# Second layer's projections as a pipeline of single tiles

## The diff under test

`phase_project` is written anew. There is no loop on the chip: 48 steps are written out, and in each step each engine does its functions for single tiles, function f for tile `step - lag`, with lags from 0 to 13. Buffers that held four tiles hold eight (`RING`). The hn pass, its transposes, its copies and its sum of squares are gone: the light part's first product is formed from xn together with v (`w1l` stands behind `wqkv1`), and the row factor, from the variance, is applied with the bias by `hidden`. The bias of v is gone from v and goes through `wproj` into `brow`. The q and k weights are multiplied into one and `weigh` takes k alone. The mid part is the upper half of the bits of the rest, read in place. Square roots, gelu and powers are taken once a group. The zeros of the shift and the flag for unsafe weights are made at the start of this stage. xn is stored in place of hn, and the gathered rows get their factor inside the attention.

In the diff, lines of the old `phase_project` are left out.

```diff
+def phase_project(nc, T, NT):
+    NH = HEADS
+    NH2 = 2 * NH
+    G = GROUP
+    RING = 2 * G
+    NG, S_ = NT // G, NT * P // 2
+    LAST_LAG = 16
...
+        xn, xT = sb("xn", [P, RING, C]), sb("xT", [P, G, CC, P])
+        qk, sq = sb("qk", [P, RING, 2 * C]), sb("sq", [P, RING, 2 * C])
+        hi, low = sb("hi", [P, G, 2 * C], BF16), sb("low", [P, G, 2 * C], BF16)
+        partsT = [sb(f"partsT{k}", [P, 2, QK_PARTS, CC, N4], BF16) for k in range(2)]
+        zb, gl, gT = sb("zb", [P, RING, P]), sb("gl", [P, RING, P]), sb("gT", [P, G, P])
+        xb, junk = sb("xb", [P, RING, C]), sb("junk", [P, 2, C])
+        st, mv = sb("st", [P, RING, 6]), sb("mv", [P, RING, 2])
+        powers, roots, u = sb("powers", [P, 2, 2, G]), sb("roots", [P, 2, 2, G]), sb("u", [P, G])
+        ms, rms, eps = sb("ms", [P, 2, G, NH2]), sb("rms", [P, 2, G, NH2]), sb("eps", [P, 1])
+        prod, wrow, brow, bvb = sb("prod", [P, D]), sb("wrow", [P, C]), sb("brow", [P, C]), sb("bvb", [P, CC, P])
+        identb, zeros, bound = sb("identb", [P, P], BF16), sb("zeros", [QK_PARTS * NH2, S_], BF16), sb("bound", [P, 1])
...
+        vz, lb = (c.enter_context(nc.psum_tensor("p_" + n, [P, 512], F32)) for n in ("vz", "lb"))
...
+        def after(eng, event, n):
+            if n > 0:
+                eng.wait_ge(event, n)
+        def mid(t):
+            return sq[:, t % RING, :].bitcast(BF16).rearrange("p (c k) -> p c k", k=2)[:, :, 1]
+            def store_parts(g):
+                b, at = g // (NG // 2), g % (NG // 2) * N4
+                for which in range(2):
+                    sp.wait_ge(parts_copied, 2 * G * (g + 1) - 1 + which)
                     for part in range(QK_PARTS):
...
         @blk.tensor
+            def turn(t):
+                pe.wait_ge(xn_ready, t + 1)
+                after(pe, xT_copied, t)
                 for ch in range(CC):
+                    last = pe.transpose(tpx[:, ch, :], xn[:, t % RING, ch * P:(ch + 1) * P], T["ident"][:, :])
+                last.then_inc(turned, 1)
+            def project(t):
+                pe.wait_ge(xT_copied, t + 1)
+                after(pe, biased, t - 1)
                 for ch in range(CC):
...
+                    last = pe.matmul(qkb[t % 2][:, :], xT[:, t % G, ch, :], T["wqkv1"][:, ch, 0:2 * C], start=ch == 0, stop=ch == CC - 1)
+                last.then_inc(qk_ready, 1)
+                after(pe, zb_ready, t)
+                after(pe, v_kept, t)
                 for ch in range(CC):
+                    last = pe.matmul(vz[:, 0:C + P], xT[:, t % G, ch, :], T["wqkv1"][:, ch, 2 * C:3 * C + P], start=ch == 0, stop=ch == CC - 1)
+                last.then_inc(vz_ready, 1)
+            def turn_hidden(t):
+                pe.wait_ge(gelu_done, t // G + 1)
+                after(pe, g_copied, t)
+                pe.transpose(tpg[:, 0, :], gl[:, t % RING, :], T["ident"][:, :]).then_inc(g_turned, 1)
+            def light(t):
+                pe.wait_ge(g_copied, t + 1)
+                after(pe, x_added, t)
+                pe.matmul(lb[:, 0:C], gT[:, t % G, :], T["w2l"][:, :], start=True, stop=True).then_inc(light_ready, 1)
+            def turn_parts(t):
+                pe.wait_ge(low_ready, t + 1)
+                for which in range(2):
+                    after(pe, parts_copied, 2 * t - 1 + which)
+                    for part, src in enumerate((hi[:, t % G, :], mid(t), low[:, t % G, :])):
                         for m in range(CC):
+                            at = which * C + m * P
+                            last = pe.transpose(tb[which][:, part, m, :], src[:, at:at + P], identb[:, :])
+                    last.then_inc(parts_turned, 1)
+            pe.wait_ge(bias_spread, CC)
...
+            for step in range(NT + LAST_LAG):
+                for f, lag in ((project, 5), (turn_parts, 13), (turn_hidden, 11), (light, 12), (turn, 4)):
+                    if 0 <= step - lag < NT:
+                        f(step - lag)
...
         @blk.scalar
+            def square(t):
+                act.wait_ge(biased, t + 1)
+                after(act, low_ready, t - RING + 1)
+                after(act, parts_turned, 2 * (t - RING + 1))
+                act.activation(sq[:, t % RING, :], qk[:, t % RING, :], ACT.Square).then_inc(squared, 1)
+            def keep_v(t):
+                act.wait_ge(vz_ready, t + 1)
+                act.wait_ge(zb_ready, t + 1)
+                act.copy(T["v"][:, t, :], vz[:, 0:C]).then_inc(v_kept, 1)
+            def root(g):
+                act.wait_ge(ms_ready, G * (g + 1))
+                after(act, normed, G * (g - 1))
+                act.activation(rms[:, g % 2, :, :], ms[:, g % 2, :, :], ACT.Sqrt, scale=1.0 / D, bias=eps[:, 0:1]).then_inc(rms_ready, 1)
+            def gelu(g):
+                act.wait_ge(zb_ready, G * (g + 1))
+                after(act, g_turned, G * (g - 1))
+                at = g % 2 * G
+                act.activation(gl[:, at:at + G, :], zb[:, at:at + G, :], ACT.Gelu).then_inc(gelu_done, 1)
+            def high(t):
+                act.wait_ge(weighed, t + 1)
+                after(act, rest_ready, t - G + 1)
+                after(act, parts_turned, 2 * (t - G + 1))
+                act.copy(hi[:, t % G, :], qk[:, t % RING, :]).then_inc(high_ready, 1)
...
+            for step in range(NT + LAST_LAG):
+                if step % G == G - 1 and 0 <= (step - 11) // G < NG:
+                    root((step - 11) // G)
+                    gelu((step - 11) // G)
+                for f, lag in ((square, 6), (keep_v, 6), (high, 12), (copy_hidden, 11), (copy_parts, 13), (copy_turn, 4)):
+                    if 0 <= step - lag < NT:
+                        f(step - lag)
...
         @blk.gpsimd
+            def weigh(t):
+                pool.wait_ge(normed, t + 1)
+                pool.tensor_tensor(qk[:, t % RING, C:2 * C], qk[:, t % RING, C:2 * C], wrow[:, :], ALU.mult).then_inc(weighed, 1)
...
+            def lowest(t):
+                pool.wait_ge(rest_ready, t + 1)
+                after(pool, parts_turned, 2 * (t - G + 1))
+                pool.tensor_tensor(low[:, t % G, :], sq[:, t % RING, :], mid(t), ALU.subtract).then_inc(low_ready, 1)
...
+            for step in range(NT + LAST_LAG):
+                if step % G == 0 and 0 <= step // G - 1 < NG:
+                    power(step // G - 1)
+                for f, lag in ((lowest, 13), (weigh, 11), (bias, 10)):
+                    if 0 <= step - lag < NT:
+                        f(step - lag)
...
         @blk.vector
+            def stats(t):
+                dve.bn_stats(st[:, t % RING, :], T["x"][:, t, :]).then_inc(o.sem, o.one())
+            def spread(g):
+                at = g % 2 * G
+                dve.wait_ge(o.sem, o.n)
+                for t in range(at, at + G):
                     dve.bn_aggr(mv[:, t, :], st[:, t, :]).then_inc(o.sem, o.one())
...
+            def normalise(t):
+                g, at = t // G, t % RING
+                dve.wait_ge(pow_ready, g + 1)
+                after(dve, turned, t - RING + 1)
+                if g >= 2 and t % G == 0:
+                    dve.wait_ge(xn_out[g % 2], g // 2 * 16)
+                dve.tensor_scalar(xn[:, at, :], T["x"][:, t, :], mv[:, at, 0:1], roots[:, g % 2, 0, t % G:t % G + 1], ALU.subtract, ALU.mult).then_inc(xn_ready, 1)
+            def score(t):
+                dve.wait_ge(xn_ready, t + 1)
+                dve.wait_ge(o.sem, o.n)
+                dve.tensor_tensor_reduce(junk[:, t % 2, :], xn[:, t % RING, :], T["routing"][:, :], 1.0, 0.0, ALU.mult, ALU.add, T["score"][:, t:t + 1]).then_inc(o.sem, o.one())
+            def bias(t):
+                dve.wait_ge(qk_ready, t + 1)
+                after(dve, high_ready, t - RING + 1)
+                after(dve, rest_ready, t - RING + 1)
+                dve.tensor_tensor(qk[:, t % RING, :], qkb[t % 2][:, :], T["bqkv1"][:, 0:2 * C], ALU.add).then_inc(biased, 1)
+            def hidden(t):
+                g = t // G
+                dve.wait_ge(vz_ready, t + 1)
+                after(dve, gelu_done, g - 1)
+                dve.scalar_tensor_tensor(zb[:, t % RING, :], vz[:, C:C + P], roots[:, g % 2, 1, t % G:t % G + 1], T["b1l"][:, :], ALU.mult, ALU.add).then_inc(zb_ready, 1)
...
+            def invert(g):
+                dve.wait_ge(rms_ready, g + 1)
+                dve.reciprocal(rms[:, g % 2, :, :], rms[:, g % 2, :, :]).then_inc(o.sem, o.one())
+                dve.wait_ge(o.sem, o.n)
+            def norm(t):
+                g = t // G
+                dve.wait_ge(squared, t + 1)
+                v = qk[:, t % RING, :].rearrange("p (h d) -> p h d", d=D)
+                dve.tensor_tensor(v, v, rms[:, g % 2, t % G, :].unsqueeze(2).to_broadcast([P, NH2, D]), ALU.mult).then_inc(normed, 1)
+            def rest(t):
+                dve.wait_ge(high_ready, t + 1)
+                dve.wait_ge(weighed, t + 1)
+                dve.wait_ge(ms_ready, t + 1)
```

(138 more changed lines are left out.)

296 lines of the change are left out of this document (64 added, 232 removed).

## What the kernel has to compute

```python
x = layernorm(x)                                  # xn in the kernel
# attention
qkv = x @ W_qkv + b_qkv                           # 256 -> 768, 16 heads of 16
q, k = _rmsnorm(q, qn_w), _rmsnorm(k, kn_w)       # rsqrt(mean(q*q over the head) + 1e-6) * weight
attn = softmax(q @ k.T * D ** -0.5) @ v
out = attn @ W_proj + b_proj
# feed-forward: a light part for all rows, a heavy one for 256 rows chosen by score
s = einsum('bnd,d->bn', x, routing_token)
h = x / norm(x) * 256 ** 0.5 * gamma              # hn in the kernel, for the light and the heavy part
light_out = gelu(h @ w1_l.T + b1_l) @ w2_l.T + b2_l
routed = take(x, top_k(coor_descent(s)))          # its hn rows are gathered
```

## The kernel as it stood

| what | value |
|---|---|
| time, median of 3 (lowest to highest) | 2349.61 us (2349.18 to 2350.59) |
| the profiled execution: its time, its span | 2351.77 us, 2350.0 us |
| busy over the span: PE, DVE, ACT, POOL | 2048.0, 1018.7, 1441.6, 371.1 us |
| granted TensorE clock over the span | 0.939 |
| mean of one in the loop of the projections: DVE v with bias (L1257), rest (L1282) | 424, 956 ns |
| the same: ACT high (L1108), mid (L1112) | 614, 618 ns |

### One profiled run, no edit

One profiled execution on the slowest core, in us unless ns is written; L12 is line 12 of the kernel. 1 busy time (PEld: TensorE's weight loads), 2 busy tenths in 40 slices (PEclk: granted clock), 3 DMA queues, 4 the chain that ended last, 5 costly groups with the idle time before them and its releaser, 6 DMA issues. The chain is left out here.

```text
span 2350.0 us, 33452 instructions
## 1 busy us (share of the span) xinstructions
PE 2048.0 (87%) x10267; PEld 897.5 (38%) x10267; DVE 1018.7 (43%) x2359; ACT 1441.6 (61%) x2079; POOL 371.1 (16%) x407
## 2 busy tenths in 40 slices
PE   2886998989989994756648999999999999999998
PEld 1454555546555552434432222222222222222237
DVE  8566686686687665676751233214100000000002
ACT  2332323333233223555548999999999999999972
POOL 5111033033033034453520000000100000000000
PEclk8897999999999997778778999999999999999999
DMA  5100000000000000212121110011100010000104
GB/s 185 63 0 1 1 0 0 0 0 0 0 0 0 0 1 0 83 51 89 45 98 40 28 28 19 24 28 28 46 18 24 27 27 27 27 23 18 27 1 152
DMA packets 58921, 72.28 MB, mean 31 GB/s; under 512 B 12670, under 2 KB 50344, under 8 KB 58856
## 3 DMA queue, kind: packets, MB, share of 16 engines
q1 hardware_dynamic: 52584, 67.48, 9.3%
q10 hardware_dynamic: 5696, 2.38, 0.4%
q0 software_dynamic: 576, 1.57, 0.2%
HBM read 45.31 MB, written 26.08 MB: 30 GB/s over the span
## 5 line engine op out<-in xcount | busy, mean ns | idle before, releaser
L1592 ACT ACTIVATE s_e<-s_sc 128x1024 f32<-128x1024 f32 (+1 forms) x1056 | 980.2, 1003 | 53.8 <-PE s_sc L1623 46.4
L1623 PE MATMUL s_sc<-s_q,s_k 99*128 99x512 bf16 x2048 | 536.7, 383 | 26.2 <-DMA s_q<-softmax_shift 24.3
L1635 PE MATMUL s_ob<-s_e,s_v 128*32 128x512 f32 x4096 | 547.1, 606 | 0.1
L1623 PEld LDWEIGHTS s_sc<-s_q,s_k 99*128 99x128 bf16 x2048 | 158.5, 98 | 535.0 <-ACT s_e L1592 392.6
L1747 DVE COPY s_o<-s_ob 128x512 f32<-128x512 f32 x32 | 22.1, 691 | 675.1 <-PE s_ob L1635 675.1
L1635 PEld LDWEIGHTS s_ob<-s_e,s_v 128*32 128x32 f32 x4096 | 80.7, 108 | 218.3 <-ACT s_e L1592 129.8
L730 ACT ACTIVATE m_th<-m_mm,t_bg 128x512 f32<-128x512 f32 (+1 forms) x48 | 33.0, 687 | 144.0 <-PE m_mm L654 144.0
L1065 PE MATMUL p_tb<-p_identb,p_parts 128*128 128x128 bf16 x384 | 36.2, 260 | 93.1 <-POOL p_parts L1175 90.3
L720 ACT ACTIVATE m_tf<-m_mm 128x352 f32<-128x352 f32 x64 | 29.7, 463 | 129.4 <-PE m_mm L621 129.3
L1980 POOL DMA_INDIRECT x_rows<-o_routed,t_slot_row x4 | 3.9, 982 | 615.3 <-DVE o_routed L2048 615.3
L645 PE MATMUL m_out<-t_wdq,m_hqT 128*128 128x256 f32 (+1 forms) x384 | 97.3, 396 | 1.1 <-ACT m_hqT L677 1.1
(11 more groups left out here) (306 smaller groups left out, 2831.3 us busy)
## 6 DMA issues: line engine op xcount, KB each, us to landing
qk_parts<-p_partsT SPq DMA_DIRECT2D x48, 256.0 KB, 2.7
s_q<-qk_parts SPq DMA_DIRECT2D x192, 64.0 KB
s_k<-qk_parts SPq DMA_DIRECT2D x192, 64.0 KB
t_x<-in_L_attn_x SPq DMA_DIRECT2D x8, 512.0 KB, 3.8
hn_rows<-t_hn SPq DMA_DIRECT2D x8, 512.0 KB, 3.8
x_rows<-t_x SPq DMA_DIRECT2D x8, 512.0 KB, 4.6
t_v<-x_rows SPq DMA_DIRECT2D x8, 512.0 KB, 7.5
out<-t_v SPq DMA_DIRECT2D x16, 256.0 KB, 2.3
```

The lines of the kernel that those rows point to most:

```text
L1592: act.activation(ex_of(s)[:, 0:n], sc[s % BANKS_][:, 0:n], ACT.Exp, scale=D ** -0.5).then_inc(S["exp_done"].sem, 1)
L1623: last = pe.matmul(sc[s % BANKS_][:, j * 512:(j + 1) * 512], ks[h][:, kt * P:(kt + 1) * P], qs[h][:, qc * 512:(qc + 1) * 512], start=True, ...
L1635: last = pe.matmul(ob[h][32 * qc:32 * qc + 32, :], vh[h][:, kt, :], ex_of(s)[:, j * 512:(j + 1) * 512], start=kt == 0, stop=kt == KT - 1)
```

## Timing with the edit

Change in run time: -2.7%.

| what | before | after |
|---|---|---|
| time, median (lowest to highest), same chip | 2350.10 us (2349.18 to 2351.80) | 2285.91 us (2285.01 to 2286.67) |
| ratio, with its 95% interval | | 0.9731 (0.9717 to 0.9746) |
| the profiled execution: its time, its span | 2351.77 us, 2350.0 us | 2286.34 us, 2284.6 us |
| granted TensorE clock over the span | 0.939 | 0.959 |
| projections stage, from the first layer's last GpSimd pass to the first load of the heads | 339.2 us | 274.3 us |

The kernel is 64.2 us faster. All of it lies in the rewritten stage: 339.2 - 274.3 = 64.9 us of the two traces. The prediction said 2322 us, with 2293 as the lower end of its range, so the change is worth more than twice the 27 us that were foreseen.

A forecast was written before the change was run, and what follows sets the result against it. A chain through the engines was to bound each group: 24 + 7.5 + 2.8 = 34.3 us, 28 us less over eight groups; about 5 more from zeros and flag, 6 lost to filling and draining, leaving 27: 2322 us, range 2293 to 2346.

The forecast's parts named there:

- a chain through the engines: Where the change acts, no engine is full; a group of four tiles takes 37.8 us, with VectorE the fullest.
- The wait of VectorE's rest for ScalarE's high: In each step VectorE's rest waits for square, copy of v and high on ScalarE: 1.9 us a tile, 7.5 a group.
- The inversion behind the table load: Once a group VectorE's inversion waits for a table load of 1283 ns and the late ScalarE: 2.8 us.
- The zeros and the flag: Between the zero memset and the load of the heads, about 5 of 5.8 us go, as both are made earlier.
- VectorE at 24 us a group: VectorE's work in a group of four tiles falls from 27.4 to 24 us, with fewer small passes.
- waits as fixed terms: VectorE's waits per group, 7.5 us for high and 2.8 us for the inversion, were added to its 24 us of work.
- filling and draining: At the ends of the 13-step pipeline: perhaps 6 us more than the old prologue.
- The rival for a slower end: TensorE granted half its clock throughout fills the step: group 39 us, kernel about 2355 us; slower was given 0.11.

## Looking back

### Why the prediction had the direction right and the size wrong

**The main cause.** The change rewrote the order of the second layer's projections and took passes out of them: a second normalisation (hn) with its transposes, copies and sum of squares, a scaling of the mean squares, a cast of the middle part, half a weighing, and the bias of v. The passes made the gain. The kernel before in its old loop, with the passes taken out alone, ran in 2302.22 us, 48.0 less than before; the new order with the old passes kept ran in 2337.99, 12.3 less, some 5 of them from zeros that are written earlier; both together, 64.2 less. A group of four tiles went from 37.8 us to 32.2 with fewer passes, to 37.3 with the new order alone and to 30.7 with both. Which pass gave how much was not separated, and the run of the passes alone leaves out the row factor, which the change applies in a VectorE pass of 338 ns a tile. The passes left several engines of one chain: ScalarE lost, by its rows before, the copy of hT (379 ns a tile), the sum of squares (412 and 186) and the cast of mid (618), against a copy of v gained (369); VectorE lost the hn pass (826), the bias of v (424) and the scaling (322), against the new pass that adds the bias of the light part's hidden values (338). Rows of before, over seven groups, that stand nowhere above:

```profile
L1112 ACT CAST p_parts<-p_sq 128x512 bf16<-128x512 f32 x28 | 17.3, 618 | 11.8 <-DVE p_sq L1282 11.0
L1093 ACT ACTIVATE p_squares<-p_xn 128x256 bf16<-128x256 f32 x28 | 11.5, 412 | 9.9 <-DVE p_xn L1224 9.9
L1087 ACT COPY p_hT<-p_tp 128x256 f32<-128x256 f32 x28 | 10.6, 379 | 0.0
```

```profile
L1266 DVE TENSOR_SCALAR p_ms<-p_ms 128x32 f32<-128x32 f32 x28 | 9.0, 322 | 1.0
```

**What held.** The prediction took the group for a chain through the engines and not for a full engine, and it is: with both parts of the change TensorE and VectorE are busy some 21 of 30.7 us each. The wait of VectorE's rest for ScalarE's high was put at 1.9 us a tile and measured 1.84. That is close in part by luck: the square, the copy of v and high, which the prediction named for it, come to 1.61 us at most (626, 370 and 614 ns), and the rest stood for a late ScalarE without a row. The inversion behind the table load was put at 2.8 us a group and measured 2.35. The zeros and the flag were put at 5 us and gave 5.0 (14.8 us between the last copy of parts and the load of the heads before, 9.8 after).

**The step that failed most: VectorE at 24 us a group.** Measured were 21.13, so 2.9 us a group and 23 over eight. The prediction took the hn pass and the bias of v (826 and 424 ns a tile) off the busy time of before and added some 250 for the bias of the hidden values: 27.4 - 4 x 1.0 = 23.4. It counted fewer small passes on top, and wrote 24 without a row for the difference, so the other savings stood at less than nothing. Two of them had rows before: the scaling (322 ns a tile, 1.3 us a group) and the inversion (four of 350 ns a group, now one of 953). A second part lies in what such a sum counts, as consecutive VectorE instructions overlap in the profile. The norm starts at 1037.45 and lasts 0.69 us, the mean square starts at 1038.05. Busy time counts the overlap once, a sum of rows twice. The rows of before sum to 203.0 us over seven groups, 29.0 a group, where the busy time is 27.4; those of the group after sum to 24.1, where it is 21.13. So 3.4 us a group were put as saved; rows against rows give 4.9, and busy against busy 6.3, as the new order sets more passes directly behind each other.

**The second: waits as fixed terms.** They were put at 7.5 + 2.8 = 10.3 us a group and came to 9.5 of idle time, 0.8 less, some 6 us over eight. Their mean was near, but they are no constants. In one group the four waits for high were 1.30, 1.58, 2.81 and 1.22 us. In a late group, where the statistics have run out, VectorE works 18.23 us instead of 21.13, and the group is as long, 30.60 against 30.66: the four waits grew from 6.9 us to 8.7, and it idled more elsewhere. Step by step the two groups are alike: 10.62, 7.79, 6.10 and 6.15 us, and 10.62, 7.79, 6.10 and 6.09. A second ring closes the short steps there: TensorE's products and transposes, ScalarE's copies of hidden and parts, the copy of xT, and the next products, 6.10 us where nothing else holds it up. Busy time and waits of one engine add up to the step by definition, but they don't say what sets it.

**The third: filling and draining.** Put at 6 us more than before, without a row. With the groups and the zeros taken off, the stage came out about 3 us shorter instead of 6 longer, a difference of 9. With 23 and 6 that is 38, the distance between the 27 us predicted and the 65 of the traces.

**The rival for a slower end**, TensorE at half its clock throughout, did not come. The granted clock rose from 0.76 in the loop before to 0.94. A small piece of it is there: after the table loads TensorE stood in two long waits, one of 2.54 us for the copy of v and one of 2.43 for the light sum, and then it was granted 0.52, the lower of its two levels (1.2 GHz), for one tile's products. These two neighbouring windows of the kernel after show it (the clock is the third number from the end):

```profile
1017.14:1027.76 10.62, 5.18 (x25) 2.79 (x26) 7.05 (x21) 6.96 (x12) 3.48 (x4) 1.00 0.08 28
1027.76:1031.28 3.52, 3.52 (x5) 1.49 (x6) 2.23 (x5) 1.26 (x3) 1.54 (x3) 0.52 0.18 65
```

The products of q and k take 3.68 us in that tile and 1.98 in the next, and its step 7.79 us where the next takes 6.10. So 1.7 us of each group are still lost to this. That they can be won back shows in one group of the kernel with the copy of v moved back to VectorE: there the 0.52 fell on the products of v, right behind the first long wait (2.81 us instead of 1.53), the products of q and k behind it took 1.98 us, that tile's step 6.10, and the group 28.84 us where the three others took 29.98 to 30.33. The clock does not explain the gain: with the new order and the old passes it rose to 0.86, and with the old order and fewer passes to 0.85, at groups of 37.3 and 32.2 us.

**Where a pass stands counts, not how full its engine is.** With the hn pass put back on VectorE ahead of the light sum (the pass that adds the light part's result to x), on the ring, 18.3 of the 64.2 us were lost (2303.38 against 2349.27 before); with the same pass behind the score, beside ScalarE's copies, 4.0 (2289.11), which the intervals do not tell from nothing. VectorE was busy 22.98 and 22.53 us a group in the two, the group took 33.76 and 30.97. A part of the 18.3 is a lower granted clock (0.87 in the groups there, 0.94 without the pass), but steps at the full clock grew as well, from 6.10 to 7.10 us. With the copy of v moved from ScalarE to VectorE the kernel took 2281.25, no slower (some 4 us less, at the edge of the intervals), though VectorE's busy time rose from 21.1 to 21.7 us a group.

### What to carry to other kernels

To price passes that leave a chain, count them on every engine of the chain, and hold like against like: busy time of the window against busy time, or sums of rows against sums of rows. A wait of an engine is the slack of its ring and not a cost of its own, so look for the ring that closes next (here two of 6.1 and 6.2 us a tile, one of them without VectorE) before adding waits to work. To part passes from order, run each alone.

### What the runs showed of the hardware

Beside GpSimd passes, a narrow VectorE `tensor_scalar` over SBUF took nearly as long as a wide one. In the kernel before, the hn pass (128x256) took 0.35 us at the start of the stage while GpSimd did next to nothing, and 826 ns on the mean in the loop; cut to 16 columns it took 0.23 us there and still 738 ns on the mean in the loop. In the new order with the old passes, a scaling of only 32 columns (0.18 us with GpSimd idle) ends where GpSimd's weighing ends, 990.93 and 990.90, and the hn pass behind it ends 0.16 us after GpSimd's low part. The views are the timelines of VectorE and then of GpSimd:

```profile
990.18 0.75 DVE L1268 TENSOR_SCALAR p_ms<-p_ms 128x32 f32<-128x32 f32 x1
...
991.77 1.01 DVE L1260 TENSOR_SCALAR p_hn<-p_xn,p_roots 128x256 f32<-128x256 f32 x1
```

```profile
989.63 1.27 POOL L1171 TENSOR_TENSOR p_qk<-p_qk,p_wrow 128x512 f32<-128x512 f32 x1 [5.16 <-DVE p_qk L1279]
...
991.53 1.09 POOL L1180 TENSOR_TENSOR p_low<-p_sq 128x512 bf16<-128x512 f32 x1
```

The Trainium skill, page "SBUF — State Buffer", section "Who interferes with whom", says that VectorE shares one of its two pairs of ports with GpSimd, that a VectorE instruction in a mode that uses both pairs, which a `tensor_scalar` can enter, contends with GpSimd, and that the one which issues first holds the shared pair for its whole instruction while the other is blocked. By that rule a narrow pass beside GpSimd costs what is left of GpSimd's pass, and the trace agrees: two of the passes of 16 columns took 1.12 and 1.20 us and ended 0.03 us after GpSimd's low parts did. It does not agree for every GpSimd pass: a power of 128x8 lasts 1.75 us, and the hn pass of 256 columns beside it, begun 0.28 us after it in the kernel with that pass ahead of the light sum, took 0.35. Narrowing a pass won nothing here (2349.74 us against 2349.27), and the same pass took 845 ns on the mean in one place and 354 in another, where GpSimd's last pass had mostly ended 0.4 us before it.
